# Mixed attention: the scaling of the selected weights moves from VectorE to GpSimd

## The diff under test

GpSimd now scales the selected weights, all eight heads of a tile, counted by a new semaphore `lowered`. Its order in a sequence is: heads 0 to 3 of tile 0, the roots of the next sequence, heads 4 to 7 of tile 0, the rotations of the next sequence, heads 0 to 3 of tile 1, the norm's power, heads 4 to 7 of tile 1. VectorE keeps the sums, each of which waits for its head's scaling; TensorE's transposes wait for the sum as before.

```diff
@@ -949,7 +949,8 @@
         MIX = 13
         mixing = signal("mixing", MIX * ST)
         mix_exp = signal("mix_exp", 3 * ST)
-        weighed = signal("weighed", 2 * U)
+        lowered = signal("lowered", ST * H)
+        weighed = signal("weighed", ST * H)
         R = H + 2
         p_tr = signal("p_tr", R * ST)
         p_ev = signal("p_ev", R * ST)
@@ -1019,7 +1020,7 @@
             norm.start(nc, pool=pool)
             turned.start(pool)
 
-            def project(c, u):
+            def roots(c):
                 for t in range(ST):
                     pool.wait_ge(prepared.sem, prepared.at(c, t + 1))
                     pool.sem_inc(norm.turns, 1)
@@ -1027,6 +1028,8 @@
                                        ALU.add).then_inc(turned.sem, 1)
                     pool.wait_ge(turned.sem, turned.at(c, 2 * t + 1))
                     pool.tensor_tensor(rms[:, t, :], ms[:, t, :], half[:, t, :], ALU.pow).then_inc(turned.sem, 1)
+
+            def rotate(c):
                 for t in range(ST):
                     k = 2 * ST + 4 * t
                     head = qk[:, t, :, 0:32]
@@ -1041,13 +1044,27 @@
                                        ALU.add).then_inc(turned.sem, 1)
                     pool.wait_ge(turned.sem, turned.at(c, k + 4))
 
+            def scale_all(c, t, heads):
+                pool.wait_ge(mixing.sem, mixing.at(c, MIX * (t + 1)))
+                pool.sem_inc(norm.turns, 1)
+                for h in heads:
+                    pool.tensor_scalar(p_all[:, t, h, 0:keys(t)], p_all[:, t, h, 0:keys(t)],
+                                       factor[:, t, 1, h:h + 1], None, ALU.mult).then_inc(lowered.sem, 1)
+
+            lowered.start(pool)
             norm.on_pool(pool, 0)
-            project(0, 0)
+            roots(0)
+            rotate(0)
             norm.on_pool(pool, 1)
 
             def main(c, u):
-                project(c + 1, 1 - u)
+                scale_all(c, 0, range(4))
+                roots(c + 1)
+                scale_all(c, 0, range(4, H))
+                rotate(c + 1)
+                scale_all(c, 1, range(4))
                 norm.on_pool(pool, c + 2)
+                scale_all(c, 1, range(4, H))
 
             pairs(pool, main)
 
@@ -1119,7 +1136,7 @@
 
                 def turn_p(h):
                     i = r + 1 + h
-                    pe.wait_ge(weighed.sem, weighed.at(c, 2 * H * t + min(2 * h + 3, 2 * H)))
+                    pe.wait_ge(weighed.sem, weighed.at(c, H * t + h + 1))
                     pe.wait_ge(p_ev.sem, p_ev.at(c, i - 1))
                     for b in range(t + 1):
                         last = pe.transpose(bank[i % 2][:, b * P:(b + 1) * P], p_all[:, t, h, b * P:(b + 1) * P],
@@ -1381,15 +1398,10 @@
                                               wide(factor[:, t, 0, :], NB), ALU.mult, ALU.mult))
                 assert k == MIX * (t + 1)
 
-            def scale_all(c, t, h):
-                dve.wait_ge(mixing.sem, mixing.at(c, MIX * (t + 1)))
-                dve.tensor_scalar(p_all[:, t, h, 0:keys(t)], p_all[:, t, h, 0:keys(t)],
-                                  factor[:, t, 1, h:h + 1], None, ALU.mult).then_inc(weighed.sem, 1)
-
             def add_window(c, t, h):
 
                 k0, count, _ = reach(t)
-                dve.wait_ge(weighed.sem, weighed.at(c, 2 * H * t + max(2 * h, 1)))
+                dve.wait_ge(lowered.sem, lowered.at(c, H * t + h + 1))
                 dve.scalar_tensor_tensor(p_all[:, t, h, k0:k0 + count], p_win[:, t, h, 0:count],
                                          factor[:, t, 2, h:h + 1], p_all[:, t, h, k0:k0 + count],
                                          ALU.mult, ALU.add).then_inc(weighed.sem, 1)
@@ -1401,12 +1413,8 @@
                                   ALU.add).then_inc(added.sem, 1)
 
             def beside(sc, st, c, u, t, fc, ft):
-                scale_all(c, t, 0)
-                scale_all(c, t, 1)
                 add_window(c, t, 0)
                 for h in range(H):
-                    if h + 2 < H:
-                        scale_all(c, t, h + 2)
                     if h + 1 < H:
                         add_window(c, t, h + 1)
                         mask(sc, st, h + 1)
```

## The program it belongs to

```python
q = _rmsnorm(_apply_partial_rope(q, cos, sin), g_qnorm)
k = _rmsnorm(_apply_partial_rope(h @ w_k, cos, sin), g_knorm)
...
ps = jax.nn.softmax(jnp.where(tok_sel, scores_full, NEG), -1)
sel_out = jnp.einsum('bhqk,bkd->bhqd', ps, v)
...
pw = jax.nn.softmax(jnp.concatenate([jnp.where(sw[None, None], scores_full, NEG), sink], -1), -1)
sw_out = jnp.einsum('bhqk,bkd->bhqd', pw[..., :t], v)
...
mixed = g[..., 0:1] * comp_out + g[..., 1:2] * sel_out + g[..., 2:3] * sw_out
```

## Baseline

| | before |
|---|---|
| median of 3 runs | 3458.04 us (3452.33 to 3477.15) |
| profiled execution, its own time | 3468.62 us |
| its span | 3466.8 us |
| TensorE busy | 2728.1 us (79%) |
| VectorE busy | 2265.8 us (65%) |
| ScalarE busy | 1746.3 us (50%) |
| GpSimd busy | 1414.4 us (41%) |
| mean granted TensorE clock | 0.836 |

### Its profile

The page is one execution under the profiler, slowest core; times in us unless marked ns, Lnnn a source line. Parts: engine busy times, 40 slices in busy tenths (PEclk is TensorE's granted clock), DMA queues, the critical chain, the costliest instruction groups (busy, mean ns, idle before and its releaser), DMA issues. The chain is left out here.

```text
span 3466.8 us, 66254 instructions
## 1 busy us (share of the span) xinstructions
PE 2728.1 (79%) x16020; PEld 2086.1 (60%) x16021; DVE 2265.8 (65%) x7275; ACT 1746.3 (50%) x4775; POOL 1414.4 (41%) x1757
## 2 busy tenths in 40 slices
PE   4777777775996554996788888888688888888878
PEld 2555555555996444996555555554466666666655
DVE  4767777676453545454555555545799899989864
ACT  3565565553332212333555555531477777767742
POOL 2212222221333441332677776741455555545521
PEclk9777777775898775898788888997799999989989
DMA  3000000000111011111000000010000000000000
GB/s 120 1 1 1 1 1 1 1 1 25 36 47 41 25 24 28 37 47 47 7 7 9 7 7 7 7 41 0 1 0 1 1 0 1 0 1 1 0 1 25
DMA packets 52397, 52.51 MB, mean 15 GB/s; under 512 B 9940, under 2 KB 44468, under 8 KB 51671
## 3 DMA queue, kind: packets, MB, share of 16 engines
q1 hardware_dynamic: 42968, 31.52, 2.9%
q0 software_dynamic: 9216, 18.89, 2.6%
HBM read 34.66 MB, written 15.73 MB: 15 GB/s over the span
## 5 line engine op out<-in xcount | busy, mean ns | idle before, releaser
L1912 POOL TENSOR_SCALAR grp_e<-grp_e,grp_inverse 128x256 f32<-128x256 f32 (+1 forms) x512 | 382.6, 766 | 159.9 <-DVE grp_inverse L2130 159.3
L2031 ACT ACTIVATE grp_e<-grp_s_all,grp_low 128x256 f32<-128x256 f32 (+1 forms) x512 | 229.5, 449 | 252.9 <-DVE grp_low L2110 242.6
L667 POOL DMA_INDIRECT moe_row<-tokens,moe_source x148 | 148.7, 1004 | 391.6 <-PE moe_ps_n L698 252.8
L2110 DVE CUSTOM_DVE_ANT_0 grp_s_all<-grp_ps_s,grp_table 128x256 f32<-128x256 f32 (+1 forms) x512 | 171.8, 355 | 101.7 <-PE grp_ps_s L1963 82.8
L2446 POOL TENSOR_TENSOR spec_dT<-spec_xT_a 128x255 f32<-128x255 f32 x64 | 61.7, 964 | 362.1 <-ACT spec_xT_a L2599 349.3
L765 DVE TENSOR_TENSOR moe_hiddenT<-moe_silu,moe_ps_b 128x512 f32<-128x512 f32 x146 | 100.4, 688 | 153.5 <-PE moe_ps_b L706 141.1
L1125 PE MATMUL mix_ps_t<-ident,mix_p_all 128*128 128x128 f32 x384 | 111.6, 349 | 111.6 <-DVE mix_p_all L1393 111.2
L1963 PE MATMUL grp_ps_s<-grp_xT,grp_qT 64*128 64x256 f32 (+1 forms) x1024 | 172.8, 420 | 30.8 <-DVE grp_low L2110 30.0
L1218 ACT ACTIVATE mix_p_all<-mix_s_all,mix_low_all 128x128 f32<-128x128 f32 (+1 forms) x265 | 119.5, 451 | 150.8 <-DVE mix_low_all L1334 150.3
L1103 PE MATMUL mix_ps_s<-mix_kx,mix_qT 128*128 128x144 f32 (+1 forms) x532 | 184.1, 440 | 9.4 <-ACT mix_qT L1212 8.6
L1151 PEld LDWEIGHTS mix_ps_o<-mix_v,mix_pT 128*128 128x128 f32 x768 | 143.7, 242 | 60.7 <-ACT mix_pT L1245 45.5
(11 more groups left out here) (378 smaller groups left out, 8129.8 us busy)
## 6 DMA issues: line engine op xcount, KB each, us to landing
slots_out<-moe_out SPq DMA_DIRECT2D x144, 64.0 KB, 1.5
moe_w<-in_moe_w SPq DMA_DIRECT2D x2, 2048.0 KB, 10.6
tokens<-moe_xn SPq DMA_DIRECT2D x16, 256.0 KB, 2.3
moe_row<-tokens,moe_source POOLq DMA_INDIRECT x148, 2.6
out<-x SPq DMA_DIRECT2D x1, 2048.0 KB, 8.7
one_found<-slots_out,one_slot_now POOLq DMA_INDIRECT x76
grp_found<-slots_out,grp_slot_now POOLq DMA_INDIRECT x64
spec_fc_w<-in_d_fc_w SPq DMA_DIRECT2D x1, 1024.0 KB
```

What stands on the lines that cost most here:

```text
L667: pool.indirect_dma_start(row[:, j % 2, :], None, tokens.rearrange("t p d -> (t p) d"), bass.IndirectOffsetOnAxis(source[:, j:j + 1], 0)). ...
L1912: pool.tensor_scalar(e[:, t, h, 0:keys(t)], e[:, t, h, 0:keys(t)], inverse[:, t, h:h + 1], None, ALU.mult).then_inc(shared.sem, 1)
L2031: act.activation(e[:, t, h, 0:keys(t)], s_all[:, h % 4, 0:keys(t)], ACT.Exp, bias=low[:, t, h:h + 1], scale=-1.0, accum_out=total[:, t, h: ...
L2110: dve.tensor_tensor_reduce(s_all[:, h % 4, 0:keys(t)], ps_s[score_bank(t, h // 2, fronted)][h % 2][:, 0:keys(t)], table[:, h, P * t:P * t ...
```

## On the chip

The edit cost 1.2% of the run time.

The change made the kernel slower: 3499.51 us median of four runs (3497.16 to 3518.51) against 3457.97 us of the kernel before, ratio 1.0116 with a 95% interval of 1.0086 to 1.0147. The profiled execution took 3499.22 us, its span 3497.4 us, the mean granted TensorE clock was 0.831. VectorE's busy time fell from 2265.8 to 2220.6 us and GpSimd's rose from 1414.4 to 1612.3 us, so the work did move; the time went the other way.

A forecast was written before the change was run, and what follows sets the result against it. VectorE was taken to bound the mixed-attention head loop, up to ScalarE's work per head. Tile 0's 1.5 us loss less tile 1's 0.2 us gain, times 16, gave 21 us, with engine slowing 24 us: 3482 us, range 3446 to 3512.

The forecast's parts named there:

- the scalings behind the roots: Tile 0, GpSimd's order: scalings of heads 4 to 7 stand behind both roots, so VectorE's sum of head 4 comes later.
- The term of 1.5 us for tile 0: Tile 0: rotations end near 312.4, where the keys' gain waited until 310.85; 1.5 us late per sequence.
- The roots were to move forward by 0.7 us: Tile 0: earlier sums of squares move the roots some 0.7 us forward, so head 4 ends near 305.7.
- A scaling was put at 0.4 us: GpSimd, tile 0: a scaling of about 0.4 us, half of 766 ns, follows the second power before head 4's sum.
- The term of -0.2 us for tile 1: Tile 1: scalings 4 to 7 stand behind the norm's power; the stall about eats the gain, 0.2 us better.
- The stall of the fifth head: Tile 1: a stall of some 0.6 us, with scalings 4 to 7 behind the norm's power.
- 1.3 us and 21 us: Mixed attention: net loss per sequence, 1.5 - 0.2 = 1.3 us, and that times 16 sequences, 21 us.
- The allowance of some 3 us for GpSimd and VectorE slowing each other: Mixed attention: a little added for the two engines slowing each other, taking the sum from 21 to 24 us.
- The way to the other side: Tile 0: squares and roots come over 2 us earlier, head 4 never waits, 1 us per sequence won: 3442 us; no own chance.
- the premise that time taken off VectorE mostly reaches the end: Loop over heads: VectorE nearly dense, TensorE and ScalarE wait for its sums; limit is ScalarE's about 1.1 us a head.

## Looking back

### Why the prediction was right in its direction and short in its sum

The main cause: in tile 0 GpSimd scales heads 4 to 7 only after both roots of the next sequence, and VectorE, which has to sum head 4 before anything else, waits 2.9 to 3.4 us per sequence for it. With all eight scalings of tile 0 put ahead of the roots and nothing else changed, the kernel took 3462.83 us (0.9983 of before, 0.9949 to 1.0017) in place of 3499.51 us. With a wait for the roots put into the kernel before, and no work moved, it took 3503.0 us (1.0116 of before, 1.0026 to 1.0207), about as long as the change.

- That the scalings behind the roots are the loss, and that a slower kernel results, was right. Of the three outcomes, though, the one that came, slower by over 1%, was given 0.27, and within 1% was given 0.63. The second power ended at 321.13 us and the scaling of head 4 began at 321.12, though its factor had been ready since about 310 us. The Trainium skill, "TensorE: Matmul & The Clock Gate", section "Architectural detail: the array is 16× 32×32, not 1× 128×128", says that the queues of VectorE and ScalarE are strictly first in, first out, and GpSimd's for each of its cores; the trace agrees, on GpSimd by that scaling, which began 11 us after its factor was ready, and on VectorE by the sum that held up the row scalings behind it.
- The term of 1.5 us for tile 0, the delay of the keys' gain at the end of the rotations, was too small; the tile lost 2.48 us in the mean of 16 sequences (25.01 against 22.53). The roots were to move forward by 0.7 us because the sums of squares would come earlier; in one sequence each, counted from the start of the tile's first mask, the second power ended at 10.89 us after and at 11.16 us before, 0.3 us. The second sum of squares still waited 0.99 us for ScalarE's squares, 0.91 us before, so relief of VectorE ahead of it could not pull it forward. A scaling was put at 0.4 us, half of a mean of 766 ns that mixed two shapes; at 128 columns it takes 604 ns. The rotations, which before began right behind the second power, now began at 323.94 us, 2.8 us behind it: the scaling of head 4, VectorE's sum and mask of it and the first row scaling lay between. The 2.8 us less the 0.3 us are the 2.5 us that the tile lost.
- The term of -0.2 us for tile 1, in which VectorE's relief was to make up for a stall behind the norm's power, had the wrong sign in the mean: it lost 1.03 us. The stall of the fifth head was 1.33 us where 0.6 us was written: some 0.4 us until the power was over, and 0.97 us for a scaling at 256 columns behind it. With all eight scalings of tile 1 ahead of the norm's power, tile 1 took 13.76 us, 0.7 us less than the 14.47 of the change. And one thing was put at nothing, TensorE's clock. Where it was 0.94 or 0.95 over tile 1, the tile took 13.15 to 13.35 us in the change with its stall, near the 13.03 to 13.33 us of most sequences before; in the ten sequences at 0.67 to 0.73 it took 14.95 to 15.09 us.
- So 2.48 and 1.03 us make 3.51 us per sequence, 56 us in sixteen, where 1.3 us and 21 us were written. That the forecast of 3482 us came as near as 17.5 us was luck: the rest of the program, which the change does not touch, took 25.2 us less in the profiled execution of the change than in that of before, and the median rose by 41.5 us only. The allowance of some 3 us for GpSimd and VectorE slowing each other was not needed: the same work in a better order, all eight scalings of each tile ahead of the roots and of the norm's power, took 3456.81 us (0.997 of before, 0.9933 to 1.0007).
- The way to the other side, in which the roots come over 2 us earlier and head 4 never waits, did not occur, and with that better order, in which head 4 does not wait, it still would not win 1 us per sequence: tiles 0 and 1 together were 0.08 us shorter than before. So the premise that time taken off VectorE mostly reaches the end did not hold. VectorE's waits for ScalarE's squares and for the roots stayed (18.4 and 15.6 us, against 16.9 and 12.9 before), and those for TensorE's scores grew from 36.3 us to 67.5 us over 60 to 785 us of the program. The clock has a part in that growth: it was 0.62 to 0.67 over 13 of the 16 tile 1s there, and these took 13.81 to 14.10 us; the other three, at 0.92 or 0.93, took 12.66 to 12.69 us. The kernel before, then that with the better order (us in total, times, longest):

```profile
DVE mix_cg L1332 <- PE mix_ps_s L1103: 36.3, 39, 2.3
```

```profile
DVE mix_cg L1347 <- PE mix_ps_s L1118: 67.5, 49, 3.1
DVE mix_p_all L1403 <- POOL mix_p_all L1051: 18.1, 7, 2.8
```

With the better order VectorE waited 18.1 us for scalings, and the kernel before stood idle for 18.0 us ahead of its own; in the change it was 83.1 us, over the same stretch.

### What to carry to other kernels

Work given to an engine that runs its list in order takes the place in that list as a dependency: whatever stands ahead of it, with all that that waits for, now stands ahead of the consumer too. Where the moved work's inputs are ready early and the neighbour's are ready late, as here, the moved work goes first; splitting it around the neighbour cost 56 us of the stage and not splitting it cost none. And a relief of one engine's busy time is worth what its waits leave: with the scalings in the better order, 256 scalings less on VectorE won nothing measurable, as it went on waiting for ScalarE's squares and the roots, and waited longer for TensorE's scores. A mean over tiles can also mix two levels of the clock: sort the tiles by the granted clock before a difference is put down to the order of the work.

### What the runs showed of the hardware

A wait in one tile can lower TensorE's clock in the next. Put into the kernel before, a wait of VectorE for the roots in tile 0, and nothing else, left tile 1 its instructions, but the granted clock over tile 1 became 0.65 to 0.69 in all 16 sequences; without the wait it was 0.79 to 0.91 in 13 of 16. One stretch of each:

```profile
339.00:354.00 15.00, 12.85 (x66) 9.94 (x65) 10.86 (x61) 9.15 (x42) 1.16 (x2) 0.69 0.00 1
```

```profile
319.10:332.40 13.30, 11.35 (x65) 9.60 (x65) 11.16 (x64) 8.59 (x37) 1.16 (x2) 0.81 0.00 0
```

The first fence is of the kernel with the wait, the second of the kernel before (the columns: stretch, its length, busy time of TensorE's matmuls, its weight loads, VectorE, ScalarE, GpSimd, granted clock, DMA share, GB/s). The two levels show in single rows, here TensorE's timeline with the wait and then before, the same two matmuls:

```profile
342.00 2.07 PE L1132 MATMUL mix_ps_o<-mix_vc,mix_p_cT 64*128 64x512 f32 x2
```

```profile
322.73 1.12 PE L1132 MATMUL mix_ps_o<-mix_vc,mix_p_cT 64*128 64x512 f32 x2
```

They take 2.07 us at 1.2 GHz and 1.12 us at 2.4 GHz. In tile 1 of the kernel with the wait they took 2.07 us in all 16 sequences, before in 2 of 16. In the sequences of these rows the clock had fallen in tile 0 of both kernels behind TensorE's longest idle time there, 3.57 us with the wait and 2.98 us before: a head's scores, two matmuls to 272 columns, took 0.64 us ahead of it and 1.11 or 1.12 us behind it. Before, the clock was up again in tile 1 by the time of the product above, and with the wait it was not. It is no simple rule of more waiting: with all eight scalings of each tile together on GpSimd, without the long wait, tile 1's clock was 0.62 to 0.67 in 13 of 16 sequences too, and the stage still no longer than before. How much of the 1.43 us in the mean that tile 1 lost by the wait is the clock was not measured apart; the three tile 1s of before at 0.68 or 0.69 took 14.18 to 14.71 us, those with the wait 14.70 to 15.05 us.

GpSimd's scaling took 604 ns for 128 columns and 963 ns for 256, so 2.8 ns a column above some 245 ns that do not depend on the size (an estimate by a line through the two means). VectorE's sum of 128 columns, which took 343 ns in the mean before, took 439 ns in the mean beside GpSimd's scalings and rotations. With the scalings in the better order, the stage was no longer than before all the same.

What stays in part open is the time behind the stage. It is the same code, and between the start of `moe_total` and the end of the span it took 2625.4 us before, 2600.2 us in the change, 2601.4 us with the wait and no work moved, 2620.2 us with the scalings of tile 0 put together, 2618.9 us with those of tile 1 and 2612.5 us with both. Some 18 of the 25 us between before and the change lie in one late stretch, from the first to the last weight load of `spec_dT`, and its length follows the granted clock: 886.3 us at 0.91 before, 868.0 us at 0.94 in the change, 863.0 us at 0.94 with the wait, and 879.9 to 880.9 us at 0.92 in the other three. Why the two kernels with the longest stage had the higher clock there, one profiled execution of each does not settle; the kernel before alone took between 3450.84 and 3498.07 us in 25 runs.
